# Summing the softmax denominators on GpSimd instead of TensorE in a causal attention stage

### Which function is being tuned?

```python
HEADS, D_MODEL, D_V = (16, 128, 64)
D_K = D_MODEL // HEADS                      # 8
B, T, _ = x.shape                           # 4, 1024
q = (x @ Wq).reshape(B, T, HEADS, D_K).transpose(0, 2, 1, 3)
k = (x @ Wk).reshape(B, T, HEADS, D_K).transpose(0, 2, 1, 3)
v = (x @ Wv).reshape(B, T, HEADS, D_V).transpose(0, 2, 1, 3)
scores = jnp.einsum('bhqd,bhkd->bhqk', q, k) / scale
scores = jnp.where(causal, -jnp.inf, scores)
attn = jax.nn.softmax(scores, axis=-1)
ctx = jnp.einsum('bhqk,bhkd->bhqd', attn, v)
return ctx.transpose(0, 2, 1, 3).reshape(B, T, HEADS * D_V) @ Wo
```

### Which lines change?

GpSimd adds up the probabilities: for each half of a pass it keeps `total`, 4 heads x 512 queries on 128 partitions, and adds each round's `probs` to it, over the part of the queries that the round has (the first two rounds of a half are added to one another). Only when a half is summed does TensorE multiply `total` by the ones, four matmuls of 512 columns, two rounds after the half's end; the matmuls of every round with the ones are gone. GpSimd also does the multiplication by the spread reciprocals in place of VectorE. The ring `probs` has 4 rounds in place of 3, and ScalarE may overwrite a slot once GpSimd has added it. The transfers of the denominators are issued by ScalarE, at rounds 3 to 6 after the half's end, those of the maxima by SyncE in place of GpSimd. The projection stands 9 rounds after the half's end in place of 8, its addition to x 10 in place of 9. The second softmax attention (WIDE not set) keeps its order.

```diff
@@ -1496,7 +1496,7 @@
     with ExitStack() as ctx:
         m = Scope(nc, ctx, tag + "a")
-        NPB = 3
+        NPB = 4 if WIDE else 3
         probs = m.sb("probs", [P, NPB, GROUP * 512])
         vs = m.sb("vs", [P, H, TPB, W])
         table = m.sb("table", [P, 2, 2, TPB, TPB])
@@ -1507,6 +1507,7 @@
         ctxT, spread = m.sb("ctxT", [P, 2, OB, 512]), m.sb("spread", [P, 2, OB, 512])
         wo = m.sb("wo", [P, NV // P, D])
         if WIDE:
+            total = m.sb("total", [P, 2, GROUP, 512])
             ones = m.sb("ones", [P, P // GROUP])
             psM, psS, psO, psD, psY = banks[0:2], banks[2:4], [banks[4:6]] * 2, banks[6], banks[7]
         else:
@@ -1535,6 +1536,7 @@
         c_ready = m.sem("c_ready")
         y_product = m.sem("y_product")
         x_ready = m.sem("x_ready")
+        summed = m.sem("summed")
         d_product, d_taken = m.sem("d_product"), m.sem("d_taken")
         VIN = 16 if WIDE else 1
         PACKS = 16 if WIDE else 16 * (GROUP + 1)
@@ -1664,12 +1666,57 @@
                     last = nc.tensor.matmul(bank[:, at:at + P], identb[:, :], lower[:, :], start=False, stop=end)
             last.then_inc(s_product, 1)
+
+
+        BEGINS = (1, ENDS[0] + 2)
+        ADDS = [[] for _ in range(SPG)]
+        for r in range(SPG):
+            half = STEPS[r][0]
+            first = ENDS[0] + 1 if half else 0
+            if r == first:
+                continue
+            if r == ENDS[half]:
+                ADDS[r] = [(256, 256, 0, False)]
+            elif r == ENDS[half] - 1:
+                ADDS[r] = [(128, 384, 0, r in BEGINS), (384, 128, 384, False)]
+                if r in BEGINS:
+                    ADDS[r].insert(0, (0, 128, None, True))
+            else:
+                ADDS[r] = [(0, 512, 0, r in BEGINS)]
+        ADDED = [len(adds) for adds in ADDS]
+
+        def adds_through(g):
+
+            return (g + 1) // SPG * sum(ADDED) + sum(ADDED[:(g + 1) % SPG])
+
+        def add_probs(pool, g):
+
+            t, r = divmod(g, SPG)
+            half = STEPS[r][0]
+            for n, (q0, nq, at, begins) in enumerate(ADDS[r]):
+                if n == 0:
+                    pool.wait_ge(p_ready, first_unit(g + 1))
+                    if r in BEGINS and t:
+                        pool.wait_ge(d_product, 2 * (t - 1) + half + 1)
+                count = adds_through(g - 1) + n
+                if count:
+                    pool.wait_ge(summed, count)
+                out = total[:, half, :, q0:q0 + nq]
+                before = probs[:, (g - 1) % NPB, :].rearrange("p (c q) -> p c q", q=512)[:, :, q0:q0 + nq] if begins else out
+                if at is None:
+                    pool.tensor_copy(out, before).then_inc(summed, 1)
+                else:
+                    width = 256 if r in ENDS else 512
+                    src = probs[:, g % NPB, 0:GROUP * width].rearrange("p (c q) -> p c q", q=width)[:, :, at:at + nq]
+                    pool.tensor_tensor(out, before, src, ALU.add).then_inc(summed, 1)
+
         def exps(act, g):
             for n in range(UNITS[g % SPG]):
                 if n == 0 and g >= NPB:
-                    act.wait_ge(pv_done, (g - NPB + 1) * OB)
+                    old = g - NPB
+                    act.wait_ge(pv_done, (old + 1) * OB)
                     if WIDE:
-                        act.wait_ge(d_product, g - NPB + 1)
+                        act.wait_ge(summed, adds_through(old + ((old + 1) % SPG in BEGINS)))
                 act.wait_ge(s_product, first_unit(g) + n + 1)
                 nc.scalar.activation(probs[:, g % NPB, n * 512:(n + 1) * 512], psS[(first_unit(g) + n) % NS][:, :], ACT.Exp).then_inc(p_ready, 1)
@@ -1692,17 +1739,12 @@
                                                     start=i == 0, stop=r == ENDS[half])
             last.then_inc(pv_done, 1)
-        def denominators(pe, g):
-            t, r = divmod(g, SPG)
-            half, units = STEPS[r]
-            if (r == 0 or r == ENDS[0] + 1) and 2 * t + half:
+        def denominators(pe, t, half):
+            pe.wait_ge(summed, adds_through(t * SPG + ENDS[half]))
+            if 2 * t + half:
                 pe.wait_ge(d_taken, 2 * t + half)
-            for i in sorted({piece[1] for unit in units for piece in unit}):
-                for n, unit in enumerate(units):
-                    for c, tile, q0, nq, at in unit:
-                        if tile == i:
-                            last = nc.tensor.matmul(psD[c * 32:(c + 1) * 32, q0 - half * 512:q0 - half * 512 + nq], ones[:, :],
-                                                    probs[:, g % NPB, n * 512 + at:n * 512 + at + nq], start=i == 0, stop=r == ENDS[half])
+            for c in range(GROUP):
+                last = nc.tensor.matmul(psD[c * 32:(c + 1) * 32, :], ones[:, :], total[:, half, c, :], start=True, stop=True)
             last.then_inc(d_product, 1)
         def take_outputs(act, g):
@@ -1717,7 +1759,7 @@
                 nc.scalar.copy(ctxT[:, half, v, :] if WIDE else stage[:, half, :], psO[half][v][:, :]).then_inc(o_taken, 1)
         def take_denominators(act, t, half):
-            act.wait_ge(d_product, t * SPG + ENDS[half] + 1)
+            act.wait_ge(d_product, 2 * t + half + 1)
             if t:
                 act.wait_ge(packed[half], PACKS * t)
             nc.scalar.copy(stage[:, half, :], psD[:, :]).then_inc(d_taken, 1)
@@ -1741,10 +1783,12 @@
             dve.wait_ge(packed[half], PACKS * KG * (k + 1))
             nc.vector.reciprocal(inverse[:, half, :, :], dens[:, half, :, :]).then_inc(inverted, 1)
+        def send_inverse(eng, k, half):
+            eng.wait_ge(inverted, 2 * k + half + 1)
+            eng.dma_start(r_dram[k, half].rearrange("(u c) (a x) -> (c a) u x", c=GROUP, x=16), inverse[:, half, :, :]).then_inc(returned[half], 16)
+
         def hand_out(sp, k, half):
-            sp.wait_ge(inverted, 2 * k + half + 1)
-            sp.dma_start(r_dram[k, half].rearrange("(u c) (a x) -> (c a) u x", c=GROUP, x=16), inverse[:, half, :, :]).then_inc(returned[half], 16)
             sp.wait_ge(returned[half], 16 * (k + 1))
             if k:
                 sp.wait_ge(c_ready, 2 * (k - 1) + half + 1)
@@ -1752,11 +1796,11 @@
             for v in range(OB):
                 sp.dma_start(spread[:, half, v, :], r_dram[k, half, v * heads:(v + 1) * heads, :].unsqueeze(1).to_broadcast([heads, P // heads, 512])).then_inc(spread_in[half], 16)
-        def normalise(dve, k, half):
-            dve.wait_ge(spread_in[half], 16 * OB * (k + 1))
+        def normalise(eng, k, half):
+            eng.wait_ge(spread_in[half], 16 * OB * (k + 1))
             if WIDE:
-                dve.wait_ge(o_taken, (2 * k + half + 1) * OB)
-            nc.vector.tensor_tensor(ctxT[:, half, :, :], ctxT[:, half, :, :], spread[:, half, :, :], ALU.mult).then_inc(c_ready, 1)
+                eng.wait_ge(o_taken, (2 * k + half + 1) * OB)
+            eng.tensor_tensor(ctxT[:, half, :, :], ctxT[:, half, :, :], spread[:, half, :, :], ALU.mult).then_inc(c_ready, 1)
         def project(pe, k, half):
             pe.wait_ge(c_ready, 2 * k + half + 1)
@@ -1779,7 +1823,7 @@
-        TAKE, INVERT, SCALE, PROJECT, ADD = (0, 3, 7, 8, 9) if WIDE else (None, 4, 8, 9, 10)
+        SUM, PACK, INVERT, RETURN, SPREAD, SCALE, PROJECT, ADD = (2, 3, 4, 5, 6, 7, 9, 10) if WIDE else (None, None, 4, None, None, 8, 9, 10)
         TAIL = SPG + 1
         def due(g, after):
@@ -1817,13 +1861,18 @@
                     load_qk(sp, 0, u)
                 if WIDE:
                     sp.wait_ge(v_sent, 16 * (NCH + 2))
-                    for u in range(NG):
+                    load_v(sp, 0, 0)
+                for pair in range(LEAD - 1):
+                    if WIDE:
+                        send_maxima(sp, pair)
+                    fetch_maxima(sp, pair)
+                if WIDE:
+                    for u in range(1, NG):
                         load_v(sp, 0, u)
-                for pair in range(LEAD - 1):
-                    fetch_maxima(sp, pair)
                 for t in range(NT):
                     if t:
-                        pack(sp, t - 1, 1)
+                        if not WIDE:
+                            pack(sp, t - 1, 1)
                         if t - 1 + NG < NT:
                             b, u = divmod(t - 1 + NG, NG)
                             sp.wait_ge(s_product, first_unit(t * SPG))
@@ -1832,16 +1881,25 @@
                                 sp.wait_ge(pv_done, t * SPG * OB)
                                 load_v(sp, b, u)
                     if 2 * t + LEAD - 1 < NPAIR:
+                        if WIDE:
+                            send_maxima(sp, 2 * t + LEAD - 1)
                         fetch_maxima(sp, 2 * t + LEAD - 1)
-                    if t and t % KG == 0:
-                        hand_out(sp, t // KG - 1, 1)
-                    pack(sp, t, 0)
+                    if not WIDE:
+                        if t and t % KG == 0:
```

(46 more changed lines are left out.)

### Where does the old version spend its time?

How to read it: one execution, slowest core, us unless ns; L and a number is a source line. 1 busy time by engine, 2 the same in 40 slices (tenths; PEclk the granted TensorE clock), 3 DMA queues, 4 the chain that set the end, 5 groups by cost and what they waited for, 6 DMA issues and landing times. The chain is left out here.

```text
span 2914.0 us, 38274 instructions
## 1 busy us (share of the span) xinstructions
PE 2514.1 (86%) x14090; PEld 1247.6 (43%) x14196; DVE 1402.5 (48%) x3039; ACT 1158.8 (40%) x2132; POOL 383.1 (13%) x386
## 2 busy tenths in 40 slices
PE   5885677999999999995546999964999999979998
PEld 3664432344444443434524455532344444435554
DVE  4864346555555555523165211144777777611110
ACT  2314241444444444444201333322466666643332
POOL 3646320000000000003422000022000000000000
PEclk9985896999999999996767999986799999989999
DMA  1004284112122121003120000014011111000001
GB/s 39 1 0 131 83 267 151 47 55 80 56 61 73 56 76 56 24 24 125 43 85 0 0 0 0 0 40 117 23 48 47 44 54 53 7 12 0 0 0 29
DMA packets 132148, 146.36 MB, mean 50 GB/s; under 512 B 32134, under 2 KB 87267, under 8 KB 131229
## 3 DMA queue, kind: packets, MB, share of 16 engines
q1 hardware_dynamic: 126876, 139.54, 15.7%
q0 software_dynamic: 5120, 4.78, 0.6%
HBM read 98.46 MB, written 45.19 MB: 49 GB/s over the span
## 5 line engine op out<-in xcount | busy, mean ns | idle before, releaser
L1606 DVE TENSOR_REDUCE smaa_table<-bank 128x4 f32<-128x512 f32 x576 | 377.7, 688 | 361.8 <-PE bank L1588 277.3
L1674 ACT ACTIVATE smaa_probs<-bank 128x512 f32<-128x512 f32 x576 | 323.9, 598 | 513.7 <-PE bank L1664 367.5
L1606 DVE TENSOR_REDUCE smba_table<-bank 128x4 f32<-128x512 f32 x576 | 369.8, 688 | 113.3 <-PE bank L1588 85.3
L1674 ACT ACTIVATE smba_probs<-bank 128x512 f32<-128x512 f32 x576 | 315.8, 600 | 205.9 <-PE bank L1664 143.4
L1690 PE MATMUL bank<-smaa_probs,smaa_vs 128*64 128x512 f32 (+3 forms) x1536 | 319.0, 508 | 4.3
L1588 PE MATMUL bank<-smbo_ks,smbo_qs 84*128 84x512 bf16 (+2 forms) x896 | 242.1, 321 | 31.7 <-PEq L1321 21.1
L1588 PE MATMUL bank<-smao_ks,smao_qs 72*128 72x512 bf16 (+2 forms) x896 | 240.5, 319 | 10.2 <-PEq L1321 5.0
L208 ACT ACTIVATE ffn_act<-bank,g_sh 128x512 f32<-128x512 f32 x128 | 87.9, 687 | 387.7 <-PE bank L263 387.7
L162 DVE SCALAR_TENSOR_TENSOR ffn_act<-bank,g_s,ffn_gate 128x512 f32<-128x512 f32 x64 | 48.0, 751 | 402.9 <-ACT ffn_gate L200 383.3
L1661 PE MATMUL bank<-smao_qs,smao_ks 74*128 74x512 bf16 (+3 forms) x768 | 232.5, 332 | 4.3 <-DMA smao_qs<-sma_m 2.1
L1661 PE MATMUL bank<-smbo_qs,smbo_ks 86*128 86x512 bf16 (+3 forms) x768 | 230.9, 331 | 4.6 <-ACT smba_probs L1674 2.7
(11 more groups left out here) (265 smaller groups left out, 3519.1 us busy)
## 6 DMA issues: line engine op xcount, KB each, us to landing
sma_v<-smap_vout SPq DMA_DIRECT2D x8, 2048.0 KB, 8.6
smaa_vs<-sma_v SPq DMA_DIRECT2D x16, 1024.0 KB, 10.3
smaa_spread<-sma_r SPq DMA_DIRECT2D x64, 256.0 KB
smao_qs<-sma_q SPq DMA_DIRECT2D x64, 144.0 KB
smao_ks<-sma_k SPq DMA_DIRECT2D x64, 144.0 KB
smbo_qs<-smb_q SPq DMA_DIRECT2D x64, 144.0 KB
smbo_ks<-smb_k SPq DMA_DIRECT2D x64, 144.0 KB
moe_wi<-in_L_ffn_wi_dram SPq DMA_DIRECT2D x16, 256.0 KB, 6.0
```

The source lines that it names most:

```text
L1606: nc.vector.tensor_reduce(out, src, AX.X, ALU.max).then_inc(m_taken, 1)
L1674: nc.scalar.activation(probs[:, g % NPB, n * 512:(n + 1) * 512], psS[(first_unit(g) + n) % NS][:, :], ACT.Exp).then_inc(p_ready, 1)
```

### How long did it take before?

| | before |
|---|---|
| time, median of 3 runs | 2914.35 us (2911.78 to 2915.07) |
| the profiled execution, its own time | 2915.74 us |
| its span | 2914.0 us |
| PE busy over the span | 2514.1 us (86%) |
| DVE busy | 1402.5 us (48%) |
| ACT busy | 1158.8 us (40%) |
| POOL busy | 383.1 us (13%) |
| first exponential of the stage to the last (L1674) | 492.0 to 1324.1 us |
| matmuls with the ones (L1704), busy | 157.0 us, x1536 |
| matmuls with the values (L1690), busy | 319.0 us, x1536 |

### What did the forecast say?

TensorE was taken to bound the stage, busy 297.7 of 300 us at full clock. The sum was 2914 - 111 + 7, rounded to 2810 us, with 2786 to 2850 in 8 cases of 10.

### Faster or slower?

The kernel now needs 5.3% more time.

| | before | after |
|---|---|---|
| time, median | 2914.71 us (2911.78 to 2915.62, 4 runs) | 3066.93 us (3066.08 to 3070.5, 4 runs) |
| ratio, with its 95% interval | | 1.0526 (1.0508 to 1.0545) |
| first exponential of the stage to the last | 492.0 to 1324.1 us | 486.0 to 1446.7 us |
| PE busy over the span | 2514.1 us | 2476.4 us |
| POOL busy over the span | 383.1 us | 965.8 us |

What follows compares the result with a forecast made beforehand.

Steps and rivals of the forecast that it cites:

- ScalarE's and SyncE's transfers have rounds of slack.: Transfers issued by ScalarE and SyncE: claimed to have rounds to spare, with no time added to the forecast for them.
- The rival named in the prediction: GpSimd's additions slow to twice 2.1 ns an element, 70 us a pass, kernel near 3200 us; slower had chance 0.06.
- about 4.2 forecast: GpSimd's sums in a full round: 2,048 elements take about 4.2 us, against a round of about 4.9.
- the forecast 35 to 42: GpSimd's added sums and scaling in a pass: 35 to 42 us, at 2.1 to 2.5 ns an element.
- GpSimd "follows": TensorE's pass shrinks from 52 to about 45 us, and GpSimd keeps up, with little room in the full rounds.
- a ring of four rounds covers a lag: The ring of four rounds: claimed to cover a lag of GpSimd; no size given.
- 111 us net: TensorE's matmuls with the ones: 143 us go in 16 passes, 32 us come back, net gain 111 us.
- 7 us: After the last round: the last sums and GpSimd's scaling, 2.1 us, are no longer hidden; 7 us added.

### Why was the prediction wrong?

**The outcome.** Forecast were 2810 us; measured were 3066.93 us, against 2914.71 before. The main cause: in the changed kernel the transfers that spread the reciprocals over the partitions were used 13.3 us after their issue in one half, as soon as they had landed, and 23.5 us after it in the next, beside the loads of queries, keys and values. The change issues them six rounds after the half's end (a round was forecast at about 5 us), one round ahead of GpSimd's product and three ahead of the projection. GpSimd then stood idle 322.2 us in the stage until they had landed, and TensorE waited 132.1 us for sums and 59.4 us for products behind it. With these transfers cut into one for each head, and nothing else changed, the median landing is 3.0 us and the kernel takes 2825.2 us, ratio 0.9686 (0.967 to 0.9702) to the kernel before. The slow landing thus costs 3066.9 - 2825.2 = 242 us.

**Where the 242 us are.** From the first exponential to the last the changed kernel takes 961 us, with the wider transfers (one for each head, on more of the DMA engines) 735 us, 226 us less; the way from the last exponential to the last projection takes 50.5 against 32.6 us, 18 us less. (The stage also starts 1 us earlier in the changed kernel, which takes the sum back to 242 or 243.) Of the 226 us, TensorE's busy time explains 70 (782 against 712 us for the same matmuls, at a mean granted clock of 0.88 against 1.00) and its idle time 156 (179 against 23 us). That the lower clock is what made the 70 us is likely, since eight records of the matmuls with the ones took 1.93 us at a granted clock of 0.50 (1.2 GHz) and 1.06 us at 1.00 (2.4 GHz); no run held the waits and changed the clock alone.

**The step that failed: "ScalarE's and SyncE's transfers have rounds of slack."** The sum put nothing on these transfers, and this was said without one transfer's landing time. The trace of the kernel before held it: after the issue at 687.02 a DMA share of 0.12 to 0.14 and 43 to 51 GB/s from 689 to 699 us, and 17.9 us from the issue to the product at 704.91. Nothing waited there, since SyncE issued the transfers 3.7 us after VectorE had begun the reciprocals. In the changed kernel 9.1 us passed between the two, and GpSimd reached its product at 703.47 us, 0.16 us before the issue at 703.63: where the prediction saw rounds of slack there was none. Issued one round earlier than the change has it, the kernel took 2916.9 us, 150 us less than with the change as it stands.

**The rival named in the prediction had the right side and the wrong mechanism.** It was GpSimd's additions slowing to twice the time, with the kernel near 3200 us. They did not slow: 2,048 elements took 4.53 us, 2.2 ns an element, against about 4.2 forecast, and all of GpSimd's work was 37.5 us a pass, inside the forecast 35 to 42. With the product made from a constant tile, so that GpSimd keeps all its work and waits for no transfer, the kernel took 2821.28 us. With almost all of the summing left out and the wait kept, it took 3030.77 us in a single execution, 36 us less than with the change as it stands. So the rate by itself costs little, and the wait costs nearly all.

**GpSimd "follows" was half right.** The prediction compared GpSimd's work in a pass with TensorE's time for one, about 45 us, and GpSimd's mean load did stay below it. But GpSimd's list, worked off in order, now held two things for TensorE, the sums and the product, and a wait for the second held up the first: TensorE waited 132.1 us for sums. Putting the product two rounds later took that wait to 2.4 us and raised the wait for the product from 59.4 to 154.3 us; the kernel still took 3020.85 us. Moving the wait down GpSimd's list didn't cure it while the projection, the last user, stayed where it was; a later projection was not tried. The step that a ring of four rounds covers a lag failed only behind this wait: ScalarE waited 118.8 us for GpSimd to free slots in the changed kernel and 5.4 us with the wider transfers.

**The gain was there, a little smaller.** Taking the matmuls with the ones out was put at 111 us net. With the transfers widened those matmuls went from 157.0 to 35.0 us busy, and TensorE's busy time between the first and the last exponential from 825 to 712 us, 113 us less. That stretch itself goes from 832 to 735 us, 97 us less, since TensorE's idle time in it rises from 7 to 23 us. The end of the stage was charged with 7 us for what nothing hides any more: the way from the last exponential to the last projection is 32.6 us in place of 25.2, so 7.4 us more. The kernel with the wider transfers beats the one before by 3.1%, where the forecast was 3.6%; what is missing is that idle time, and the forecast size of the gain itself held.

### What carries over to other kernels?

Before a transfer is reissued from another place, read its landing time and the rounds from its issue to every user, the last one too; a pipeline in which nothing waits may be hiding a 13 us transfer, as this one did. Count the time from when the issue is really reached, and not from the numbers of the rounds. A DMA share that stands at 2/16 while one transfer runs is a sign that the transfer is narrow: cut it so that a large dimension is outermost, which brought 242 us here. And don't put a wait for a transfer ahead of work that TensorE needs in the same in-order queue.

### What did the runs show of the hardware?

- Two transfers of 256 KB with 2 heads outermost ran at a DMA share of 0.13, two engines of 16, and 50 GB/s; as four of 128 KB with 64 partitions outermost they reached 177 GB/s in a 2 us window, with a median landing of 3.0 us. The price is in ScalarE's queue: issuing the four took 2.44 us in place of 1.09 us for the two.
- The narrow pair took 13.3 us from issue to product alone, and 23.5 us beside the loads of queries, keys and values in SyncE's queue. In both cases GpSimd was waiting when the pair landed. That the pair and the loads share DMA engines is the likely reason; it was not tried by itself.
- GpSimd's additions in place, float32: 512 elements 1.27 us, 1024 2.35 us, 1536 3.44 us, 2048 4.53 us, a straight line of (4.53 - 1.27) / 1536 = 2.1 ns an element and about 0.2 us to begin with. The largest took 4.53 us on the mean both in the changed kernel (TensorE busy 80% of a 300 us window, VectorE 42%) and with one transfer for each head (98% and 56%).
- TensorE's granted clock was 1.00 in the 2 us after 739, when the engine had been idle since 737.76, 0.72 in the next 2 us and 0.50, the lower of its two levels (1.2 GHz in place of 2.4), when it started again at 745.19. Eight records of 512 columns took 1.93 us there, and 1.06 us at 1.00.
